# A four-layer graph network on one core: layer 0 multiplies x by its weights first, sums are turned, and the barrier's rows go in two halves

## The edit

- All of `x` is loaded ahead of the first slab. TensorE turns it in eight sets of 512 rows (`flip_set`), VectorE copies each set out of PSUM, TensorE multiplies it by layer 0's weights (`project_set`), and VectorE copies the product over `x`. Three products into a spare bank (`keep_busy_ahead`) follow. The first slab's products begin with the projected rows.
- Behind each chunk of layer 0 `weights` no longer multiplies by `w0`: it turns the sums with the identity.
- `x` itself is overwritten, so GpSimd loads each chunk's rows of it once more for the residual (`load_residual`).
- The degrees of a chunk come from one product of both slabs' partial sums, which VectorE adds up afterwards.
- At the barrier the first chunk's variances, roots, factors and scaling run in two halves of two blocks.

Helpers of the sets and cuts of the barrier's `row_factors`, which follow the same halves, are left out where "..." stands.

```diff
+AHEAD = 3
+X_QUARTERS = ((1, 0), (1, 1), (0, 0), (0, 1))
+X_SETS = 2 * len(X_QUARTERS)
...
+        def x_set(g):
+            a, h = X_QUARTERS[g // 2]
+            first = BLOCK_SET * (BLOCK_SET * a + 2 * h + g % 2)
+            return a, h, slice(first, first + BLOCK_SET)
+        def set_of(at):
+            a, b = at // (BLOCK_SET * BLOCK_SET), at % BLOCK_SET
+            return 2 * X_QUARTERS.index((a, b // 2)) + b % 2
+        def set_bank(g):
+            return (y_own, own_turned)[g % 2][:, :]
+        def set_rows(g):
+            return (agg_t, own_t)[g % 2]
+        def set_product(g):
+            return (y[:, :], agg[:, 1, :])[g % 2]
+        def residual_of(c):
+            return (biased, own_rows)[c % 2]
...
-                    if k == 0:
-                        load_x(engine, slab_part(k, t), h, quadrants)
...
+            for a, h in X_QUARTERS:
+                load_x(sp, a, h, (0, 1))
...
+            pool.dma_start(w0[:, :], w_degree).then_inc(w0_loaded, 16)
...
+            def load_residual(c):
+                if c >= 2:
+                    pool.wait_ge(y_read, c - 1)
+                a, s = divmod(c, BLOCK_SET)
+                for q in range(QUADRANTS):
+                    pool.dma_start(residual_of(c)[lanes(q), :, :], x_by_chunk[a, s, q]).then_inc(residual_loaded, 16)
             def make_biased(c):
+                pool.wait_ge(residual_loaded, LOAD * (c + 1))
                 if c == 0:
-                    for a in range(SLABS):
-                        for h in range(2):
-                            pool.wait_ge(x_loaded[a][h], LOAD)
                     pool.wait_ge(first_constants_loaded, FIRST_CONSTANTS)
-                else:
-                    pool.wait_ge(y_read, c)
-                nc.gpsimd.tensor_tensor(biased[:, :, :], even[:, x_chunk(c), :],
+                nc.gpsimd.tensor_tensor(residual_of(c)[:, :, :], residual_of(c)[:, :, :],
                                         bias0[:, :, :].to_broadcast([P, BLOCK_SET, FEATURES]),
                                         ALU.add).then_inc(biased_made, 1)
...
+                of_slabs = sums[:, 0:SLABS * GROUPS].rearrange("p (t g) -> p t g", t=SLABS)
                 for q in range(QUADRANTS):
-                    done = nc.scalar.activation(row_degrees[lanes(q)],
-                                                sums[lanes(q), BLOCK_SET * q:BLOCK_SET * (q + 1)], ACT.Copy)
+                    done = nc.scalar.activation(slab_degrees[lanes(q)],
+                                                of_slabs[lanes(q), :, BLOCK_SET * q:BLOCK_SET * (q + 1)], ACT.Copy)
                 done.then_inc(degree_copied, 1)
...
-            def root_first():
-                act.wait_ge(first_var, 1)
-                nc.scalar.activation(std[:, 0, :], mean_var[:, 0, :, 1], ACT.Sqrt, bias=eps[:, 0:1]).then_inc(first_std, 1)
-            def normalize_first():
-                act.wait_ge(first_norm, 1)
-                for b in range(BLOCK_SET):
+            def root_first(h):
+                act.wait_ge(first_var, h + 1)
+                nc.scalar.activation(std[:, 0, two(h)], mean_var[:, 0, two(h), 1], ACT.Sqrt, bias=eps[:, 0:1],
+                                     ).then_inc(first_std, 1)
+            def normalize_first(h):
+                act.wait_ge(first_norm, h + 1)
+                for b in (2 * h, 2 * h + 1):
                     done = nc.scalar.activation(odd[:, b, :], unnormed(BATCHNORM, 0, b), ACT.Identity,
                                                 scale=self_rstd[:, b:b + 1], bias=minus_mean[:, 0, b:b + 1])
-                    if b < 2:
+                    if h == 0:
                         done.then_inc(first_normed, 1)
-                done.then_inc(x_normed, 1)
+                if h:
+                    done.then_inc(x_normed, 1)
...
-            root_first()
+            root_first(0)
             scale_products(3)
-            normalize_first()
+            root_first(1)
+            normalize_first(0)
+            normalize_first(1)
...
+            def keep_turned(g):
+                dve.wait_ge(set_flipped, g + 1)
+                if g >= 2:
+                    dve.wait_ge(set_projected, g - 1)
+                nc.vector.tensor_copy(set_rows(g)[:, :], set_bank(g)).then_inc(set_turned, 1)
+            def keep_projected(g):
+                dve.wait_ge(set_projected, g + 1)
+                _, _, blocks = x_set(g)
+                nc.vector.tensor_copy(even[:, blocks, :].rearrange("p b d -> p (b d)"), set_product(g)).then_inc(x_projected, 1)
             def invert(c):
                 dve.wait_ge(degree_copied, c + 1)
+                step(nc.vector.tensor_reduce(row_degrees, slab_degrees.rearrange("p t b -> p b t"), AXIS.X, ALU.add))
...
             def variances_first():
                 for h in range(2):
                     dve.wait_ge(first_flipped, h + 1)
                     for b in (2 * h, 2 * h + 1):
                         last = row_statistics(0, b)
-                step(last)
-                for b in range(BLOCK_SET):
-                    last = nc.vector.bn_aggr(mean_var[:, 0, b, :], stats[:, 0, b, :])
-                last.then_inc(first_var, 1)
-            def factors_first():
-                dve.wait_ge(first_std, 1)
-                row_factors(0, self_rstd[:, 0:BLOCK_SET], slice(0, BLOCK_SET), first_norm, following=1)
+                    step(last)
+                    if h == 0:
+                        for b in range(2):
+                            last = nc.vector.bn_aggr(mean_var[:, 0, b, :], stats[:, 0, b, :])
+                        last.then_inc(first_var, 1)
+            def factors_first(h):
+                dve.wait_ge(first_std, h + 1)
+                row_factors(0, self_rstd[:, two(h)], two(h), first_norm, following=h)
...
+            for g in range(X_SETS + 1):
+                if g < X_SETS:
+                    keep_turned(g)
+                if g:
+                    keep_projected(g - 1)
...
-            factors_first()
+            factors_first(0)
+            factors_first(1)
             for m in range(1, CHUNKS):
+                if m == 2:
+                    dve.wait_ge(rows_flipped, m)
+                    statistics(BATCHNORM, m)
                 variances(BATCHNORM, m)
                 if m > 1:
                     turn(SAGE, 0, TURNED_RING + m - 3)
-                factors(BATCHNORM, m, m + 1 if m + 1 < CHUNKS else None)
+                factors(BATCHNORM, m, m + 1 if 1 < m < CHUNKS - 1 else None)
...
-                    pe.wait_ge(x_loaded[m // BLOCK_SET][at % BLOCK_SET // 2], LOAD)
+                    pe.wait_ge(x_projected, set_of(at) + 1)
...
+            def flip_set(g):
+                a, h, blocks = x_set(g)
+                pe.wait_ge(x_loaded[a][h], LOAD)
+                if g >= 2:
+                    pe.wait_ge(set_turned, g - 1)
+                for b in range(BLOCK_SET):
+                    last = nc.tensor.transpose(set_bank(g)[:, columns(b)], even[:, blocks.start + b, :], ident[:, :])
+                last.then_inc(set_flipped, 1)
+            def project_set(g):
+                pe.wait_ge(set_turned, g + 1)
+                if g >= 2:
+                    pe.wait_ge(x_projected, g - 1)
+                else:
+                    pe.wait_ge(w0_loaded, 16)
+                for b in range(BLOCK_SET):
+                    last = nc.tensor.matmul(set_product(g)[:, columns(b)], set_rows(g)[:, columns(b)], w0[:, :],
+                                            start=True, stop=True)
+                last.then_inc(set_projected, 1)
+            def keep_busy_ahead():
+                pe.wait_ge(x_projected, X_SETS)
+                pe.wait_ge(early_loaded, LOAD)
+                for _ in range(AHEAD):
+                    last = nc.tensor.matmul(y_own[:, :], ident[:, :], even[:, x_set(0)[2], :].rearrange("p b d -> p (b d)"),
+                                            start=True, stop=True)
+                last.then_inc(between_done, 1)
...
-                for t in range(SLABS):
-                    last = nc.tensor.matmul(sums[:, 0:GROUPS], fold[:, :, :].rearrange("p u j -> p (u j)"),
-                                            row_parts[:, c % 2, t, :], start=t == 0, stop=t == SLABS - 1)
-                last.then_inc(degree_done, 1)
+                nc.tensor.matmul(sums[:, 0:SLABS * GROUPS], fold[:, :, :].rearrange("p u j -> p (u j)"),
+                                 row_parts[:, c % 2, :, :].rearrange("p t g -> p (t g)"), start=True, stop=True,
+                                 ).then_inc(degree_done, 1)
...
+                    if layer == DEGREE:
+                        last = nc.tensor.transpose(y[:, columns(b)], agg_t[:, columns(b)], ident[:, :])
+                        continue
+                    by = w1_t[:, 1, :] if layer == CONCAT else w3_neighbour[:, :]
                     last = nc.tensor.matmul(y[:, columns(b)], agg_t[:, columns(b)], by, start=layer != CONCAT, stop=True)
...
+            place_ident()
```

(65 more changed lines are left out.)

## The computation

```python
# layer 0
x = layernorm(x + ((adj @ x + beta[:, None] * x) / (adj.sum(1) + beta)[:, None]) @ kernel + bias)
# layer 1
x = layernorm(x + relu(concat([x, adj @ x], -1) @ W.T + b))
# layer 2: batch norm over the 4096 rows, then leaky relu
h = adj @ (x @ W2) + b2
x = layernorm(x + leaky(gamma * (h - h.mean(0)) / sqrt(h.var(0) + eps) + beta2, 0.2))
# layer 3
x = layernorm(x + x @ W_self + (adj @ x / max(adj.sum(1), 1)[:, None]) @ W_neigh)
```

## Baseline

| what | value |
|---|---|
| median of 3 runs (range) | 974.73 us (974.39 to 975.7) |
| the profiled execution's own time | 973.4 us |
| its span in the trace | 971.6 us |
| TensorE (PE) busy | 947.0 us, 97% of the span |
| VectorE (DVE) busy | 725.9 us, 75% |
| ScalarE (ACT) and GpSimd (POOL) busy | 220.1 us and 177.9 us |
| DMA | 273.71 MB, mean 282 GB/s |
| chain that ended last | PE 90%, DMA 4%, ACTq 3% |

### One profiled run, no edit

How to read it: one execution, slowest core, us unless ns; L and a number is a source line. 1 busy time by engine, 2 the same in 40 slices (tenths; PEclk the granted TensorE clock), 3 DMA queues, 4 the chain that set the end, 5 groups by cost and what they waited for, 6 DMA issues and landing times.

```text
span 971.6 us, 8116 instructions
## 1 busy us (share of the span) xinstructions
PE 947.0 (97%) x2638; PEld 456.1 (47%) x2638; DVE 725.9 (75%) x1133; ACT 220.1 (23%) x807; POOL 177.9 (18%) x105
## 2 busy tenths in 40 slices
PE   4999999999999999999999999999999999999997
PEld 1344444444444545545454444444444444444455
DVE  3579788887777776677767777777777977777764
ACT  0447655465111111111101000000016111101111
POOL 2767887775000000000000000000012000000000
PEclk9999999999999999999999999999999999999999
DMA  9999999999999989898798999999977899999900
GB/s 265 332 310 350 354 346 308 296 283 299 332 311 312 278 262 298 249 284 257 264 294 261 306 304 295 313 302 324 287 253 172 276 319 315 326 298 284 308 17 22
DMA packets 157946, 273.71 MB, mean 282 GB/s; under 512 B 6192, under 2 KB 38992, under 8 KB 157904
## 3 DMA queue, kind: packets, MB, share of 16 engines
q1 hardware_dynamic: 80992, 137.34, 47.1%
q10 hardware_dynamic: 76512, 135.31, 44.9%
q0 software_dynamic: 400, 0.54, 0.2%
HBM read 271.07 MB, written 2.10 MB: 281 GB/s over the span
## 4 chain that ended last, share of the span: by engine, by line
PE 90%; DMA 4%; ACTq 3%; ACT 1%; issue 1%; POOL 1%; DVE 1%
PE agg L1033 82%; DMA raw<-in_adj 4%; PE agg L980 2%; PE y L1098 2%; ACTq L267 2%; ACTq L292 1%; ACT projected L437 1%; PE agg L989 1%; PE y_own L1114 1%; PE y L1096 1%; PE y_own L1067 1%; POOL projected L384 0%; PE rows_turned L1106 0%; PE own_turned L1056 0%; PE sums L1079 0%
## 5 line engine op out<-in xcount | busy, mean ns | idle before, releaser
L729 DVE STREAM_TRANSPOSE turned<-raw 128x1024 f32<-128x1024 f32 x496 | 605.0, 1234 | 201.3 <-PE agg L1033 160.9
L1033 PE MATMUL agg<-turned,odd 128*128 128x512 f32 x960 | 419.6, 593 | 1.7 <-ACT odd L547 1.7
L1033 PEld LDWEIGHTS agg<-turned,odd 128*128 128x128 f32 x960 | 179.5, 191 | 210.7 <-issue 205.2
L1033 PE MATMUL agg<-turned,even 128*128 128x512 f32 x512 | 227.0, 601 | 6.9 <-DMA even<-in_x 4.9
L1033 PE MATMUL agg<-turned,projected 128*128 128x512 f32 x512 | 220.6, 593 | 0.0
L384 POOL TENSOR_TENSOR projected<-raw 128x1024 f32<-128x1024 f32 x64 | 149.1, 2363 | 65.4 <-DMA raw<-in_adj 47.9
L1033 PEld LDWEIGHTS agg<-turned,even 128*128 128x128 f32 x512 | 97.0, 193 | 124.9 <-issue 107.9
L1033 PEld LDWEIGHTS agg<-turned,projected 128*128 128x128 f32 x512 | 97.3, 191 | 120.3 <-issue 119.8
L437 ACT ACTIVATE projected<-projected 128x256 f32<-128x256 f32 x256 | 102.6, 403 | 45.1 <-POOL projected L384 38.2
L425 POOL TENSOR_TENSOR even<-even,normed_t 128x512 f32<-128x512 f32 x7 | 8.8, 1265 | 496.2 <-ACT normed_t L534 496.2
L478 ACT ACTIVATE std<-mean_var,eps 128x4 f32<-128x4 f32 x30 | 9.0, 299 | 192.8 <-DVE mean_var L793 192.7
(11 more groups left out here) (142 smaller groups left out, 330.5 us busy)
## 6 DMA issues: line engine op xcount, KB each, us to landing
raw<-in_adj SPq DMA_DIRECT2D x112, 1024.0 KB, 14.4
raw<-in_adj ACTq DMA_DIRECT2D x112, 1024.0 KB, 16.0
raw<-in_adj SPq DMA_DIRECT2D x32, 256.0 KB, 9.8
raw<-in_adj ACTq DMA_DIRECT2D x32, 256.0 KB, 10.8
raw<-in_adj SPq DMA_DIRECT2D x16, 512.0 KB, 14.5
raw<-in_adj ACTq DMA_DIRECT2D x16, 512.0 KB, 16.0
out<-even SPq DMA_DIRECT2D x28, 64.0 KB, 14.2
even<-in_x SPq DMA_DIRECT2D x8, 128.0 KB, 10.5
```

The source lines that it names most:

```text
L729: done = nc.vector.transpose(turned[:, p % TURNED_RING].rearrange("p b (g r) -> p g b r", g=GROUPS), squares)
L1033: last = nc.tensor.matmul(agg[:, k % 2, :], operand, turned[:, p % TURNED_RING, b, :], start=n == 0 and b == 0, stop=n == PAIRS - 1 and b ...
```

## Expected

Loads of `adj` were taken to bound the kernel until about 78 us, TensorE from 83 us on. Terms: 974.7 - 4 (layer 0) - 0.8 (barrier) + 1 (start), about 971; predicted 971.0 us, range 965.5 to 977.5.

## Measured

The kernel needs nearly the same time, 0.36% less.

The changed kernel takes 971.43 us, the median of nine runs (970.52 to 973.65), against 975.34 us for the kernel before beside it (973.78 to 977.9). The ratio is 0.9964, with a 95% interval of 0.9955 to 0.9974: faster by 3.9 us.

What follows compares the result with a forecast made beforehand.

Steps and rivals of the forecast that it cites:

- That TensorE's order bounds layer 0 once the loads are through: Layer 0 from 83 us on: TensorE works without a gap, so whatever leaves its order shortens the span.
- The two terms there: Layer 0 chunks: turns replacing weights save 0.4 us, one degrees product 0.17, some 0.57 a chunk; seven chunks, 4 us.
- The barrier: First product there waits 1.70 us for normalised rows; two blocks instead of four should bring it 0.8 us earlier.
- The charge of 1 us for the new start: Start, projection ahead of the first product: 1 us lost for the later slabs and the residual's 2 MB.
- the loads' bound: Until about 78 us loads of `adj` end the waits; this was to take up most of the start's difference.
- That a working TensorE avoids the slow products: First 48 products of the kernel before: 3.2 us lost to slow pace, which an already working TensorE may save.
- That the loads stand behind this: Start: later first products and saved slow pace both lie ahead of the loads of `adj`, which take up most.

## Afterwards

### Why the prediction was right in its sum and wrong at the start

The main cause of the measured 3.9 us is the two small parts of the change, not the projection. With one product for the degrees and the halves at the barrier, and no projection at all, the kernel took 971.73 us against 974.92 (ratio 0.9962); the whole change has 0.9964; and with the projection but without the two small parts it took 974.59 against 974.92 (0.9996, interval 0.9982 to 1.0009). By the trace with the projection alone it gives 2.7 us in the settled part of layer 0; by the medians most of that is lost at the start.

- **That TensorE's order bounds layer 0 once the loads are through** was right. The chunks follow each other without a gap, and every instruction taken out shows in the time from chunk to chunk: 28.80 us before, 28.58 with one product for the degrees, 28.35 with turns instead of weights, 28.13 with both.
- **The two terms there** were forecast at 0.4 us a chunk for the weights and 0.17 for the degrees, over seven chunks, 4 us. The sum was right by two errors that cancel: the chain of waits has 0.45 and 0.21, over the six chunks whose weights and degrees come behind the degrees of chunk 1. From there to the long run of products in layer 2 the trace of the whole change is 4.07 us shorter (462.77 to 458.70).
- **The barrier**, forecast 0.8 us earlier, gave 0.97 in every trace that has the two halves, and with the halves put alone into the kernel before it took 973.16 us against 974.14.
- **The charge of 1 us for the new start is the step that failed**, in its reasons more than in its size. The first products of `adj` were to begin at 20 to 22 us, and the loads' bound was to take up most of the delay. They began at 26.16 us, 11.1 later than before: the weights' load, which nothing had needed so early before, landed at 10.4 us and held TensorE for 3.7; the first sets ran at the slow pace, 1.06 us for four turns instead of 0.60; and the eight sets follow each other every 1.33 us even at full pace. The granted clock reads 1.00, the 2.4 GHz level, for the whole of the first 26 us, so the rows of the instructions, not the clock column, show the pace. And the loads' bound had little room: in the trace before, TensorE stood idle for only 2.8 us between its first product and the degrees of chunk 1, so what the steadier pace and the cheaper instructions did not make up stayed lost. Behind those degrees the two traces with the projection and the start as it was changed are 4.4 and 5.0 us late. The first of them, with the projection alone, gets back 2.72 us up to the long run of products in layer 2 (462.77 to 460.05 us).
- **That a working TensorE avoids the slow products** was right: 44 products took 19.05 us, 0.43 each, against 48 in 23.85 before, which is worth the forecast 3.2 us. With the cheaper turns and degrees of the first two chunks and other small waits gone, 6.0 of the 11.1 us are made up, in spite of a wait of 2.5 us for the copied sums of chunk 1; 5.0 are left behind the degrees of chunk 1.
- **That the loads stand behind this** is only partly shown. With the weights of layer 0 loaded first, the first product came 3.8 us earlier, the wait for those sums fell to 1.3 us, and the degrees of chunk 1 ended 4.24 us earlier; 1.18 us were given back up to layer 2, 0.9 of them in a new wait for turned squares. So in these traces, one execution of each kernel, most of the lost 5 us goes with the late load of the weights. The median was 970.78 us (ratio 0.9960), within the interval of the change, so the time does not confirm it. Whether the loads, the folding or ScalarE's order holds the copied sums was not settled: with the second load of x taken off GpSimd the wait was gone in the trace, but the runs scattered from 971.24 to 984.63 us. No run leaves out the three filling products, which take 2.7 us right ahead of the first product.

The forecast of 971.0 us met 971.43 in part by luck. The turns, degrees and barrier together give 4.07 + 0.97 = 5.04 us; the median gives 3.9, so by this estimate the start costs about 1.1 us there. That is close to the 1 us charged, though neither the delay nor what was to take it up was as forecast; with the projection alone the same estimate (2.72 less the measured 0.33) gives 2.4 us, and in the profiled execution of the change it is 5.0. That execution, at 973.4 us, is among the longest of its kernel, and the profiled one of the kernel before, also 973.4, is below all nine beside it. The forecast credited the projection with 1.8 us net (2.8 for the weights less 1), and the run with the projection alone shows 0.3. The two small parts were forecast at 2.0 us, gave 2.0 when run one at a time and 3.2 together. The stages explain 2.3 of these; the rest is not explained by a stage and may be the varying start: the kernel before itself has medians from 974.14 to 975.34 us over the three sets of runs.

The Trainium skill's page "TensorE: Matmul & The Clock Gate", section "Part 4: PE-mode transpose", gives about 275 ns for a 128x128 transpose in one kernel, beside a figure for bf16 in isolation. The turns of the sums in this trace, in float32, have a mean of 274 ns, and agree; what they cost on the path is 0.44 us for four, since they overlap.

### What to carry to other kernels

Where one engine runs without a gap, what is taken from its order comes back in full (0.45 and 0.21 us a chunk here), and small changes that leave the rest alone are surest: merging two products into one and halving a short chain gave 3.2 us, where moving a whole layer's projection gave 0.3. Before charging a late start to a bound that is to absorb it, look how long the busy engine really stands idle there: here the chain of waits stood on the loads up to 78 us, while TensorE, once it had begun, was idle for only 2.8 us in all. Work moved ahead of the first product waits for all its inputs, the smallest too: list what each early instruction waits for. One profile of a kernel whose start varies by microseconds cannot rank changes of that size; compare the settled stages of the traces, and take the start from repeated times.

### What the runs showed of the hardware that was not expected

A load of 64 KB issued by GpSimd beside the first traffic took 6.6 us to land, longer than loads of 128 KB of x issued earlier by SyncE (issues up to 30 us: operation, count, size, median us to landing):

```profile
...
even<-in_x SPq DMA_DIRECT2D x8, 128.0 KB, 4.5
...
w<-in_L_gnn_kernel POOLq DMA_DIRECT2D x1, 64.0 KB, 6.6
...
```

With SyncE issuing it ahead of x it took 2.5 us; issuer and place in the order changed together, so which of them did it is not shown:

```profile
...
w<-in_L_gnn_kernel SPq DMA_DIRECT2D x1, 64.0 KB, 2.5
...
```

A turn of a 128x128 float32 block is one instruction in the trace where a product with the weights is two, and the path shows just that: 0.44 us for four blocks against 0.89. The degrees' two products of 16 columns (four instructions) cost 0.35 us, one of 32 columns (two instructions) 0.14.
